# Graph 0's neighbours gathered in two parts, and neighbour selection run two graphs ahead instead of three

**Trace summary.** The page is one execution under the profiler, slowest core; times in us unless marked ns, Lnnn a source line. Parts: engine busy times, 40 slices in busy tenths (PEclk is TensorE's granted clock), DMA queues, the critical chain, the costliest instruction groups (busy, mean ns, idle before and its releaser), DMA issues.

```text
span 1678.3 us, 20621 instructions
## 1 busy us (share of the span) xinstructions
PE 1040.3 (62%) x6130; PEld 680.4 (41%) x6146; DVE 1253.3 (75%) x3519; ACT 681.8 (41%) x1119; POOL 1078.8 (64%) x1056
## 2 busy tenths in 40 slices
PE   0000201876786766967784778677877786668777
PEld 0000101446443643446342644364436443544373
DVE  6896686899869996899689977996467554844472
ACT  1000002544454534544454445454446454535443
POOL 0077777777677767777777767776777777760000
PEclk9999999878888787968987788888897899789889
DMA  6042335413452326231542244222612251112000
GB/s 193 34 140 70 96 103 171 135 49 84 120 184 61 85 62 220 84 90 41 175 146 54 79 153 151 61 59 58 191 46 61 51 188 46 49 46 88 1 1 12
DMA packets 95559, 156.95 MB, mean 94 GB/s; under 512 B 20326, under 2 KB 62316, under 8 KB 95340
## 3 DMA queue, kind: packets, MB, share of 16 engines
q1 hardware_dynamic: 62060, 88.62, 16.1%
q0 software_dynamic: 33280, 66.13, 15.2%
HBM read 142.09 MB, written 12.58 MB: 92 GB/s over the span
## 4 chain that ended last, share of the span: by engine, by line
DVE 29%; POOL 26%; PE 17%; issue 17%; ACT 5%; DMA 3%; SPq 1%; POOLq 1%; DVEq 0%; ACTq 0%
POOL gath L399 26%; DVE best L857 3%; PE psA L1183 3%; DVE score L888 3%; PE psA L1251 3%; DVE stats L709 3%; DVE found L809 2%; ACT hn L549 2%; DVE top L807 2%; PE psB L1295 2%; DMA gath<-h_rows,order 1%; DVE tmp L868 1%; PE psB L1148 1%; PE psC L1159 1%; DVE found L792 1%
## 5 line engine op out<-in xcount | busy, mean ns | idle before, releaser
L399 POOL DMA_INDIRECT gath<-h_rows,order x976 | 1006.8, 1032 | 379.0 <-issue 300.5
L857 DVE TENSOR_REDUCE best<-gath 128x128 f32<-128x3200 f32 (+3 forms) x64 | 223.0, 3493 | 83.7 <-DMA gath<-h_rows,order 83.2
L510 ACT ACTIVATE prob<-score,negmax 128x1024 f32<-128x1024 f32 x128 | 147.1, 1149 | 122.4 <-DVE negmax L888 70.7
L1148 PE MATMUL psB<-ident,hn 128*128 128x128 f32 x192 | 53.3, 435 | 220.3 <-ACT hn L549 197.5
L1183 PE MATMUL psA<-mask,score 128*128 128x512 bf16 x752 | 166.1, 381 | 1.3 <-issue 0.7
L549 ACT ACTIVATE hn<-xs,shift,root 128x128 f32<-128x128 f32 x168 | 66.9, 480 | 212.7 <-DVE shift L722 212.7
L1295 PE MATMUL psB<-prob,gz 128*128 128x512 f32 x256 | 128.3, 630 | 18.7 <-ACT gz L520 18.5
L1251 PE MATMUL psA<-gn,probT 128*128 128x128 f32 x1024 | 134.0, 289 | 0.0
L1148 PEld LDWEIGHTS psB<-ident,hn 128*128 128x128 f32 x192 | 34.4, 217 | 234.5 <-ACT hn L549 210.2
L1251 PEld LDWEIGHTS psA<-gn,probT 128*128 128x128 f32 x1024 | 128.6, 205 | 0.8
L1227 PE MATMUL psC<-exactly,before_bf 128*128 128x208 bf16 x8 | 2.3, 286 | 189.1 <-DVE exactly L824 189.1
(11 more groups left out here) (168 smaller groups left out, 2328.4 us busy)
## 6 DMA issues: line engine op xcount, KB each, us to landing
raw<-in_adj_dram SPq DMA_DIRECT2D x64, 512.0 KB
kraw<-in_adj_dram SPq DMA_DIRECT2D x64, 512.0 KB, 5.9
gath<-h_rows,order POOLq DMA_INDIRECT x976, 2.5
h<-in_x_dram SPq DMA_DIRECT2D x8, 512.0 KB, 8.2
h_rows<-h SPq DMA_DIRECT2D x8, 512.0 KB, 3.5
xs<-in_x_dram SPq DMA_DIRECT2D x8, 512.0 KB, 4.4
hn<-agg_rows SPq DMA_DIRECT2D x8, 512.0 KB, 7.6
out_dram<-xs SPq DMA_DIRECT2D x8, 512.0 KB, 3.5
```

What stands on the lines that cost most here:

```text
L399: return nc.gpsimd.indirect_dma_start(out=dst[0:parts], out_offset=None, in_=h0_rows[q][:, :], in_offset=bass.IndirectOffsetOnAxis(ap=orde ...
L510: nc.scalar.activation(prob[:, t % 2, :], score[:, t % 2, :], ACT.Exp, bias=negmax[:, t:t + 1], scale=-1.0, accum_out=total[:, t:t + 1]).t ...
L857: V.tensor_reduce(out=best[:, t, :], in_=rows.rearrange("p (s c) -> p c s", c=C), axis=AX_X, op=ALU.max).then_inc(reduced, 1)
L1148: last = nc.tensor.transpose(dst[:, t * P:(t + 1) * P], src[:, t * P:(t + 1) * P], ident[:, :])
```

**Old kernel.**

- median time: 1683.72 us
- the profiled execution's time: 1680.1 us
- its span: 1678.3 us
- busy: PE, DVE, ACT, POOL: 1040.3, 1253.3, 681.8, 1078.8 us
- gathers on GpSimd: 976 (122 a graph), mean 1032 ns
- chain of waits by engine: DVE 29%, POOL 26%, PE 17%, issue 17%, ACT 5%, DMA 3%

**Reference program.**

```python
def _L0_gnn_ref(A, X, W, b):
    mask = A != 0
    pri = -jnp.arange(N, dtype=jnp.float32)
    scores = jnp.where(mask, pri, neg_inf)
    vals, idx = jax.lax.top_k(scores, S)          # S = 25
    valid = vals > neg_inf
    feats = jax.vmap(lambda x, i: x[i])(X, idx)
    feats = jnp.where(valid[..., None], feats, neg_inf)
    agg = feats.max(axis=2)
    degree = mask.sum(axis=-1)
    agg = jnp.where((degree <= S)[..., None], jnp.maximum(agg, 0.0), agg)
    h = jnp.concatenate([X, agg], axis=-1)
    return jax.nn.relu(jnp.einsum('bnf,fo->bno', h, W) + b)
```

**Modification.**

- Graph 0's first eight neighbours per node are selected first, for four tiles at a time, and gathered in node order (64 gathers); their maxima are kept in `lin0`. The rest of the selection and the sort go on meanwhile. The slots from the ninth on are gathered in sorted order (59 gathers), reduced and scattered as before, and `join_eight` takes the maximum of both.
- Selection in the loop works on graph g+2 instead of g+3. `listed` and `hand_over` are gone: `list_nodes` writes `order` directly, near the end of iteration g. The start no longer selects graph 2's last five tiles and graph 3's first three.
- The one-hot matrices of graphs 0 and 1 lie in the memory of `mask` instead of `kinds`, so `kinds` of graph 0 is loaded and copied from the beginning. Adjacency loads of graph 0 are issued before the weights.

```diff
@@ -26,6 +26,12 @@
+
+
+EIGHT = 8
+LAST0 = tuple(max(s - EIGHT, 1) for s in SLOTS)
+FIRST0 = (64, 0, 81, 17, 23, 27, 30, 31)
...
@@ -135,6 +140,11 @@
+
+        wide = score[:, :, :].rearrange("p a n -> p (a n)").rearrange("p (t j) -> p t j", t=T)
+        eight_order = order[1][:, :, 0:EIGHT]
+        eight_best = lin0[:, :].rearrange("p (t c) -> p t c", t=T)
+        onehot0 = mask[:, :, :].bitcast(F16)
...
@@ -240,6 +252,10 @@
+        def rows_of(g, t):
+
+            return 16 * (EIGHT + LAST0[t] - SLOTS[t]) + 16 * SLOTS[t] * (g + 1)
+
...
@@ -292,8 +308,10 @@
+            load_adj(0, 2)
             store_h0(0, 0)
-            load_adj(0, 2)
+            for t in range(3, T):
+                load_adj(0, t)
...
@@ -308,28 +326,22 @@
-            load_adj(0, 3)
             load_x0(1, 1)
+            load_adj(1, 0)
+            load_adj(1, 1)
             for t in range(3):
                 load_kinds(0, t, first=True)
+            for t in range(3, T):
+                load_kinds(0, t)
             load_x(0, 0)
-            for t in range(4, T):
-                load_adj(0, t)
-            load_adj(1, 0)
-            load_adj(1, 1)
             store_h0(1, 1)
             for t in range(2, T):
                 load_adj(1, t)
-            for t in range(T):
+            load_x(1, 1)
+            for t in range(4):
                 load_adj(2, t)
-            for t in range(5):
-                load_adj(3, t)
-            load_x(1, 1)
-            for t in range(3, 6):
-                load_kinds(0, t)
             load_agg(0, first=True)
-            for t in range(6, T):
-                load_kinds(0, t)
+            load_adj(2, 4)
...
@@ -395,6 +407,19 @@
+            def gather_eight():
+
+                pool.wait_ge(h0_stored, 16)
+                pool.sem_inc(pool_turn, 1)
+                for h in range(2):
+                    pool.wait_ge(eight_ready, h + 1)
+                    for t in TILES[h]:
+                        for s in range(EIGHT):
+                            row = EIGHT * t + s
+                            nc.gpsimd.indirect_dma_start(
+                                out=gath[:, row * C:(row + 1) * C], out_offset=None, in_=h0_rows[0][:, :],
+                                in_offset=bass.IndirectOffsetOnAxis(ap=eight_order[:, t, s:s + 1], axis=0)).then_inc(gathered[t], 16)
...
@@ -412,9 +437,21 @@
-                if FREED[t] is not None and not (first and FREED[t] <= 0):
+                if first:
+                    pool.wait_ge(eight_reduced, FREED0[t])
+                elif FREED[t] is not None:
                     pool.wait_ge(reduced, 8 * g + FREED[t])
                 pool.sem_inc(pool_turn, 1)
+                if first:
+                    for s in range(LAST0[t]):
+                        row = FIRST0[t] + s
+                        gather_slot(q, t, EIGHT + s, gath[:, row * C:(row + 1) * C]).then_inc(gathered[t], 16)
+                    if EIGHT + LAST0[t] < SAMPLES:
+                        beyond = pool.value_load(order[q][0:1, t, EIGHT + LAST0[t]:EIGHT + LAST0[t] + 1], min_val=0, max_val=N)
+                        gather_rest(q, t, g, FIRST0[t], EIGHT + LAST0[t], beyond)
+                    if t >= 1:
+                        pool.sem_inc(rest_done, 1)
+                    return
...
@@ -816,6 +850,29 @@
+            def list_eight(h):
+
+                w = slice(TILES[h][0], TILES[h][-1] + 1)
+                spread(0, TILES[h], EIGHT)
+                for t in TILES[h]:
+                    dve.wait_ge(dve_step, spread_done[t])
+                    last = V.max(top[0][:, t, 0:EIGHT], found[:, t, 0:EIGHT, :].rearrange("p s b -> p (s b)"))
+                link(last)
+                V.tensor_scalar(eight_order[:, w, :], top[0][:, w, 0:EIGHT], -1.0, float(N), ALU.mult, ALU.add).then_inc(eight_ready, 1)
+
+            def reduce_eight(t):
+                dve.wait_ge(gathered[t], 16 * EIGHT)
+                dve.sem_inc(dve_turn, 1)
+                V.tensor_reduce(out=eight_best[:, t, :],
+                                in_=gath[:, EIGHT * t * C:EIGHT * (t + 1) * C].rearrange("p (s c) -> p c s", c=C),
+                                axis=AX_X, op=ALU.max).then_inc(eight_reduced, 1)
+
+            def join_eight():
+
+                dve.wait_ge(eight_reduced, T)
+                dve.wait_ge(agg_in, 16)
+                V.tensor_tensor(flat(hn[:, :, :]), flat(hn[:, :, :]), lin0[:, :], ALU.max).then_inc(eight_joined, 1)
...
@@ -829,28 +886,23 @@
-            def mark(placed_at):
+            def mark(placed_at, place_of=onehot):
...
                 for t in range(T):
-                    last = V.tensor_scalar(onehot[:, t, :], countdown[:, :], position[:, t:t + 1], None, ALU.is_equal)
+                    last = V.tensor_scalar(place_of[:, t, :], countdown[:, :], position[:, t:t + 1], None, ALU.is_equal)
                 last.then_inc(onehot_ready, 1)
 
-            def list_nodes(g, nodes):
+            def list_nodes(g, q):
+
                 dve.wait_ge(lists_ps, g + 1)
-                return V.tensor_scalar(nodes[:, :, :], sorted_keys, -1.0, float(N), ALU.mult, ALU.add)
-
-            def hand_over(g, q):
-
-                dve.wait_ge(agg_scattered, 16 * T * (g + 1))
-                dve.sem_inc(dve_turn, 1)
-                dve.wait_ge(lists_taken, g + 1)
-                V.tensor_copy(order[q][:, :, :], listed[:, :, :]).then_inc(lists_ready, 1)
-
-            def reduce(g, t):
-
-                rows = gath[:, FIRST[t] * C:(FIRST[t] + SLOTS[t]) * C]
-                dve.wait_ge(gathered[t], 16 * SLOTS[t] * (g + 1))
+                V.tensor_scalar(order[q][:, :, :], sorted_keys, -1.0, float(N), ALU.mult, ALU.add).then_inc(lists_ready, 1)
...
+            def reduce(g, t, first=False):
+
+                begin, count = (FIRST0[t], LAST0[t]) if first else (FIRST[t], SLOTS[t])
+                rows = gath[:, begin * C:(begin + count) * C]
+                dve.wait_ge(gathered[t], rows_of(g, t))
...
@@ -912,11 +964,11 @@
                     if ahead:
                         for tile, n in along[3 * t:3 * t + 3]:
-                            select_pass(g + 3, 1 - q, tile, n)
+                            select_pass(g + 2, q, tile, n)
                         if t == 4:
-                            spread(1 - q, 1)
+                            spread(q, SPREADS[1])
                         if t >= 5:
-                            pick(1 - q, 1, ((0, 1), (2, 3), (4, 5, 6))[t - 5])
+                            pick(q, 1, ((0, 1), (2, 3), (4, 5, 6))[t - 5])
 
             def invert_sum(g, t):
...
@@ -1003,19 +1053,19 @@
-                if left >= 3:
-                    spread(o, 0)
-                    pick(o, 0)
+                if left >= 2:
+                    spread(q, SPREADS[0])
+                    pick(q, 0)
                 if left >= 1:
                     reduce(g + 1, 3)
...
@@ -1035,24 +1085,24 @@
                 if left >= 1:
                     reduce(g + 1, 5)
                 split(g, 0)
-                if left >= 3:
+                if left >= 2:
                     mark(placed_at)
                 if left >= 1:
                     reduce(g + 1, 6)
                     reduce(g + 1, 7)
-                if left >= 4:
-                    select(g + 4, q, (0,), range(0, 7))
+                if left >= 3:
+                    select(g + 3, o, (0,), range(0, 7))
                 divide(g, 0)
-                if left >= 4:
-                    select(g + 4, q, (0,), range(7, PASSES))
+                if left >= 3:
+                    select(g + 3, o, (0,), range(7, PASSES))
                 elu(g, 0)
-                if left >= 4:
-                    select(g + 4, q, (1, 2), range(0, 5))
+                if left >= 3:
+                    select(g + 3, o, (1, 2), range(0, 5))
                 split(g, 1)
+                if left >= 2:
+                    list_nodes(g + 2, q)
                 if left >= 3:
-                    list_nodes(g + 3, listed).then_inc(lists_taken, 1)
-                if left >= 4:
-                    select(g + 4, q, (1, 2), range(5, PASSES))
+                    select(g + 3, o, (1, 2), range(5, PASSES))
                 divide(g, 1)
                 elu(g, 1)
...
@@ -1061,61 +1111,60 @@
-            for t, s in HALVED.items():
-                last = V.memset(gath[P // 2:P, (FIRST[t] + s) * C:(FIRST[t] + SLOTS[t]) * C], 0.0)
-            settled = step(last)
-            dve.wait_ge(dve_step, settled)
             dve.sem_inc(x_final, 1)
             dve.wait_ge(consts_ready, 3)
             head(0, 0)
-            select(0, 0, (0, 1))
+            for h in range(2):
+                for t in TILES[h][::2]:
+                    select(0, 0, (t, t + 1), range(MAKE + 1), first=True)
+                list_eight(h)
+            for t in range(0, 6, 2):
+                select(0, 0, (t, t + 1), range(MAKE + 1, PASSES), first=True)
+                if t >= 2:
+                    reduce_eight(t // 2 - 1)
```

(174 more changed lines are left out.)

1 line of the change is left out of this document (removed).

**Estimate beforehand.** The kernel was taken to alternate between GpSimd's gathers and a nearly full VectorE. A 46 us gain by graph 2 and a 71 us loss gave +25 us on the span, shaded down to 1700 us, range 1675 to 1718.

**Effect.** Run time went up by 1.4%.

The changed kernel takes 1704.81 us (median of four, 1702.53 to 1710.71) against 1683.94 us (the kernel before, now with a fourth execution): a ratio of 1.014, 95% interval 1.0121 to 1.0158. It is slower by 20.9 us.

What follows compares the result with a forecast made beforehand.

Steps and rivals of the forecast that it cites:

- gain in the start: Graph 0's first gather at about 28 us instead of 81.6, graph 1 at about 197 instead of 254.7; graph 2 46 us earlier.
- larger loss in the loop: In every iteration the gathers wait for a later list: 195 us per graph against about 181, +71 us in the sum.
- Wait for the list: GpSimd before a graph's gathers: 13 us idle, closing a ring through tile 2's reduction and the list, 195 us.
- The last ring: The final turn before graph 7, with no following selection: 185 us, putting graph 7's start at 1357 instead of 1332.
- The sum: Whole span: -46 + 71 = +25 us, shaded down a little because VectorE's other waits may shrink at tile 2.
- The strongest way to be faster, 1672 us: Ring closes only at tile 7, 190 us; loss 48 us or less, with an earlier first gather; faster had chance 0.24.

**Why the prediction was right.**

The prediction said 1700 us, slower, from a gain in the start and a larger loss in the loop. Both parts are there in the trace, and each was run by itself.

**The main cause.** Selecting two graphs ahead instead of three makes the sorted list of the next graph ready about 15 us after GpSimd could have gone on, in each of six graphs (12.7 us in the last). This wait closes a ring: GpSimd's gathers wait for the list, VectorE waits for the gathered rows of tile 2, and it writes the next list only behind that. One turn takes 194.5 us, where the graphs followed each other every 178.8 us before (893.8 us over five). The loop part alone, with graph 0 gathered in one piece as before, took 1757.0 us: it costs 74.5 us. The changed kernel's instructions with the list written 6.9 us sooner took 1663.8 us against 1704.8. That gives back 41 us; how much of the rest goes with the work of selecting one more graph inside the loop no run separates.

**Gain in the start: right.** It was said that GpSimd's first gather moves from 81.6 to about 28 us, graph 1's from 254.7 to 197 and iteration 0 from 295 to 215. Measured: 26.4, 197.0 and 213.6 us. Graph 2's start was put at 392 us and came at 391.2.

**What the gain is worth depends on the loop.** With the old loop the new start made the kernel 23.5 us faster (1659.05 us), and not by the 47 us by which graph 2's gathers begin sooner in the changed kernel: there graph 2's selection stands before iteration 0 and holds it to 274 us. Moving that selection into the loop frees the start, and this is also what makes the lists late. The two parts are one trade, which is why their separate effects, -23.5 and +74.5 us, do not add up to the +20.9 of both.

**Wait for the list: right, the size a little low.** Said: 13 us of GpSimd idle per graph, a ring of 92 + 101.6 + 1.3 = 195 us closing at tile 2. Measured: 15.3 to 15.6 us in five graphs and 91.7 + 101.5 + 1.3 = 194.5 us. The 13 us were counted from graph 3's first gather at 620.4 us; counted as the trace does, from the end of the scatter before it at 618.0, the same sum gives 15.3. The sum of the ring does not use the 13 us.

**The last ring: mis-sized.** It was put at 185 us, since no selection follows in iteration 5; it took 190.9 us (1169.9 to 1360.8). VectorE's timeline there, from the last reductions to the list:

```profile
1342.41 3.94 DVE L909 TENSOR_REDUCE best<-gath 128x128 f32<-128x1152 f32 x2
1349.50 0.69 DVE L998 TENSOR_TENSOR aggT<-psA,probT 128x512 f32<-128x512 f32 x1 [3.15 <-PE psA L1232]
1351.15 0.69 DVE L998 TENSOR_TENSOR aggT<-psA,probT 128x512 f32<-128x512 f32 x1 [0.96 <-PE psA L1232]
1353.83 0.69 DVE L1003 SCALAR_TENSOR_TENSOR hcT<-prob,probT 128x512 f32<-128x512 f32 x1 [1.98 <-ACT prob L605]
1355.50 0.69 DVE L1003 SCALAR_TENSOR_TENSOR hcT<-prob,probT 128x512 f32<-128x512 f32 x1 [0.98 <-ACT prob L605]
...
1357.56 0.69 DVE L987 TENSOR_TENSOR prob<-psB,score 128x512 f32<-128x512 f32 x1 [0.76 <-ACT score L616]
...
1359.54 0.36 DVE L899 TENSOR_SCALAR order<-psC 128x208 uint32<-128x208 f32 x1
```

With the selection passes gone, VectorE waits for TensorE and ScalarE instead: the brackets add up to 7.8 us, against 1.4 us in the iteration around 570 us. The list comes 13.2 us after the last reductions, only about 3 us sooner than elsewhere; the prediction had counted on 10.

**The sum.** Said: -46 + 71 = +25 us. The two spans give -47.3 + 75.8 + 1.3 = +29.8 us, of profiled executions that lie 5.9 us above their median (the changed kernel) and 3.8 us below it (the kernel before); the medians differ by 20.9 us. The sum was then shaded by 9 us, from 1709 to 1700 us, for waits that shrink while VectorE stands at tile 2. The median does not decide on this, since it lies within 5 us of both, so that the shaded figure came this close is in part luck; the trace speaks against it. From tile 2 to the list it is 101.5 us against 101.6 before. Between the list and tile 2's reduction VectorE's other waits did shrink, from 17.2 to 11.9 us in iteration 1, but VectorE waits 21.8 us for rows in the same stretch, and the ring runs through GpSimd's gathers there: nothing is gained.

**The strongest way to be faster, 1672 us, did not come.** It assumed that the ring closes only at tile 7. In the changed kernel tiles 6 and 7 are reduced without a wait in every iteration that still selects. With tile 2's reduction moved behind 19.5 us of other work the kernel took 1692.1 us: waits appeared at tiles 3 and 7, the ring then closed at tile 7, and it shrank by 2.2 us only, to 192.3 us. So even the ring through tile 7 is 2 us longer than the 190 us that the prediction gave it.

**A repeated gap.** GpSimd's gap of 12.7 to 15.6 us before each of six graphs is what the Trainium skill, "Perfetto Trace Analysis", section "Optimization Strategy", calls consistent bubbles: the same gap on an engine that should be saturated "can mean there isn't enough SBUF/PSUM for the next tile to be allocated". The trace agrees that the same gap repeats. What is missing here is not room alone: the buffer `listed` held one graph's list, but only selection three graphs ahead had a list to put there. With both back (the run with the new start alone) GpSimd waits 0.30 to 2.6 us between graphs; `listed` without the earlier selection was not run.

**What to carry to other kernels.**

Before a stage is moved closer to its consumer, draw the ring: from the consumer's start through whatever it feeds to the stage's own end. If that is longer than the present period, the difference is lost in every pass, and a gain in the start is paid back after a few. Here GpSimd had at most 2.5 us of idle time between two graphs before, and giving up one graph of lead (with it `listed`, 416 bytes a partition) brought a wait of 15 us a graph. In a ring the order of instructions on the shared engine counts, and not only how many there are: with the list written 6.9 us sooner the six rings came out 42.0 us shorter, though no work was saved. And when a wait is moved away, ask for the next one in the ring: behind tile 2's it was tile 7's, about 2 us away.

**What the runs showed that was not expected.**

- Filling instructions hide waits. With the seven selection passes moved from before the division to behind it, VectorE waited 4.3 us for TensorE there instead of 0.5, and of an expected advance of the list by 10.8 us 6.9 were left. In the last ring, without any selection passes, the same happened (7.8 us of waits instead of 1.4).
- Most gathers cost GpSimd 0.94 us and a gap of 0.30 us (the mean of all is 1.03 us). From a graph's first gather to the reduction of tile 7's rows it took 172 to 174 us in graphs 1 to 6 (in the run with tile 2's reduction moved, where tile 7 is waited for) and 168.5 us in graph 7 of the kernel before; what makes the difference is open. The gathered rows land 2.5 us after issue (median). The Trainium skill, "DMA: Bandwidth & Descriptors", section "Anatomy of one DMA — SWDGE (gpsimd) path", gives 2.0 us plus bytes / 436e3 for one transfer on this path; by that, an estimate for 64 KB is 2.15 us, somewhat below what the trace shows.
